# Shifted token chunks by transfer, and query norms applied inside the exponential

**Profile.** One profiled execution on the slowest core, in us unless ns is written; L12 is line 12 of the kernel. 1 busy time (PEld: TensorE's weight loads), 2 busy tenths in 40 slices (PEclk: granted clock), 3 DMA queues, 4 the chain that ended last, 5 costly groups with the idle time before them and its releaser, 6 DMA issues. The chain is left out here.

```text
span 1035.6 us, 21351 instructions
## 1 busy us (share of the span) xinstructions
PE 904.3 (87%) x8423; PEld 688.2 (66%) x8423; DVE 695.2 (67%) x1080; ACT 625.4 (60%) x1360; POOL 503.7 (49%) x265
## 2 busy tenths in 40 slices
PE   3898998989679999999997998699999999979872
PEld 2555555646368888888775675588788888756551
DVE  2644535353479988898872454898888988724775
ACT  0233333333168788887874774687888887767550
POOL 0500001050266667766750554766767666505663
PEclk9799999999879999999998998899999999999995
DMA  7200000000011111111110000111111111100001
GB/s 251 58 2 21 1 1 21 1 1 1 0 32 33 33 33 38 37 33 33 33 43 1 1 1 0 32 33 33 33 33 39 37 33 33 34 10 1 22 21 41
DMA packets 26349, 29.56 MB, mean 29 GB/s; under 512 B 5986, under 2 KB 17164, under 8 KB 25996
## 3 DMA queue, kind: packets, MB, share of 16 engines
q1 hardware_dynamic: 24076, 25.32, 9.9%
q10 hardware_dynamic: 2176, 2.88, 0.8%
HBM read 9.05 MB, written 2.10 MB: 11 GB/s over the span
## 5 line engine op out<-in xcount | busy, mean ns | idle before, releaser
L928 POOL TENSOR_TENSOR qkr<-rc,rs 128x1024 f32<-128x1024 f32 x64 | 152.0, 2376 | 123.9 <-DVE qkn L1053 113.1
L930 POOL TENSOR_TENSOR rn<-ss,mhalf 128x16 f32<-128x16 f32 x64 | 186.3, 2911 | 41.3 <-DVE ss L1073 40.8
L966 ACT ACTIVATE prb<-ps,nmx 128x128 f32<-128x128 f32 x512 | 138.8, 391 | 0.0
L958 ACT ACTIVATE pT<-ps 128x512 f32<-128x512 f32 x128 | 77.6, 606 | 69.5 <-PE ps L1102 69.5
L1093 PE MATMUL ps<-wqkv_main,hT_rest 128*128 128x512 f32 x192 | 91.2, 475 | 14.7 <-ACT sq L998 10.0
L1039 DVE TENSOR_TENSOR rc<-ps,tcos 128x1024 f32<-128x1024 f32 x64 | 78.4, 1224 | 36.8 <-PE ps L1095 36.7
L1028 DVE TENSOR_REDUCE nmx<-ps 128x4 f32<-128x512 f32 x128 | 82.5, 686 | 24.9 <-PE ps L1126 24.9
L1102 PE MATMUL ps<-ident,prb 128*128 128x128 f32 x512 | 84.1, 288 | 14.8 <-ACT oT L980 13.9
L1053 DVE TENSOR_TENSOR qkn<-qkr,rn 128x1024 f32<-128x1024 f32 x64 | 85.7, 1340 | 5.8 <-POOL rn L930 5.6
L347 ACT ACTIVATE prob<-ps,nmax 128x128 f32<-128x128 f32 (+7 forms) x32 | 23.7, 741 | 98.0 <-DVE nmax L434 98.0
L296 POOL TENSOR_TENSOR yrs<-yvar,mhalf 128x4 f32<-128x4 f32 x8 | 8.1, 1007 | 153.8 <-DVE yvar L426 153.8
(11 more groups left out here) (166 smaller groups left out, 2152.7 us busy)
## 6 DMA issues: line engine op xcount, KB each, us to landing
VA<-VB SPq DMA_DIRECT2D x128, 130.0 KB, 2.3
out<-VB SPq DMA_DIRECT2D x8, 256.0 KB, 2.3
rel<-in_c_rel ACTq DMA_DIRECT2D x1, 1536.0 KB, 8.0
wqkv<-in_L_ffn_wqkv SPq DMA_DIRECT2D x2, 768.0 KB, 4.2
xin<-in_L_attn_x SPq DMA_DIRECT2D x3, 512.0 KB, 4.0
rot<-in_c_rot SPq DMA_DIRECT2D x1, 1024.0 KB
w<-in_L_ffn_w SPq DMA_DIRECT2D x2, 341.0 KB
xin<-in_L_attn_x ACTq DMA_DIRECT2D x1, 512.0 KB, 4.6
```

Source lines behind the costliest of these rows:

```text
L928: nc.gpsimd.tensor_tensor(qkr[:], rc[:], rs[:], ALU.add).then_inc(add_r, 1)
L930: nc.gpsimd.tensor_tensor(rn16[:, j % 2, :], ss16[:, j % 2, :], mhalf[:], ALU.pow).then_inc(rn_r, 1)
L966: last = nc.scalar.activation(prb[:, j % 2, k, :], ps[:, BS + f, h * P:(h + 1) * P], ACT.Exp, bias=nmx[:, k:k + 1])
```

**Timings so far.**

| what | value |
|---|---|
| time, median of 3 runs (lowest to highest) | 1034.78 us (1034.17 to 1034.8) |
| the profiled execution's own time | 1037.4 us |
| its span in the profile | 1035.6 us |
| TensorE matmul busy | 904.3 us (87%) |
| TensorE weight load busy | 688.2 us (66%) |
| VectorE busy | 695.2 us (67%) |
| ScalarE busy | 625.4 us (60%) |
| GpSimd busy | 503.7 us (49%) |
| granted TensorE clock, mean | 0.954 of full |

**Computes.**

```python
def shift_token(t):
    t1, t2 = jnp.split(t, 2, axis=-1)
    t2 = jnp.pad(t2, ((0, 0), (1, 0), (0, 0)))[:, :-1]
    return jnp.concatenate([t1, t2], axis=-1)

def _layer(x, wqkv, qs, ksc, wo, lg, lb, w1, b1, w2, b2):
    h = shift_token(x)
    q, k, v = jnp.split(h @ wqkv, 3, axis=-1)      # then split into heads
    q = l2norm(q) * qs
    k = l2norm(k) * ksc
    q, k = rotary_xpos(q, k)
    o = local_attention(q, k, v)                    # masked softmax(8 q k) v
    x = x + o @ wo
    h = shift_token(x)
    h = layer_norm(h) * lg + lb
    a, g = jnp.split(h @ w1 + b1, 2, axis=-1)
    return x + (a * gelu(g)) @ w2 + b2

x = layernorm(x + attention(x))
x = layernorm(x + ffn(x))                           # ffn: two times _layer
```

**Modification.** The two halves of a shifted chunk are no longer copied by ScalarE; SyncE starts two transfers from SBUF to SBUF for a chunk, two chunks ahead, into a buffer hT that is now double and lives through the whole kernel. To make room, wqkv and rot are staged in the half of XS that is unused in the first part; the zeros in its first column are written later. ScalarE still makes hT_main.

Queries are transposed unscaled. VectorE multiplies the keys alone by their inverse norms (128x512 in place of 128x1024). The inverse query norm becomes the per-partition scale of the exponential, and one further VectorE operation of 128x8 multiplies the negated maxima by it to make the bias. Both halves of the heads wait for it. qkr holds queries three deep, rn16 four deep. The value added outside the window is -1e24 instead of -1e30.

```diff
@@ SyncE
+            def shifted(c):
+                g, b, o = l * B * NC + c, l * B + c // NC, c % NC * CH
+                sp.wait_ge(x_r, FIRST + g + 1)
+                if g >= 2:
+                    sp.wait_ge(h_r, FIRST + g - 1)
+                sp.dma_start(hT[0:D // 2, g % 2, :], XS[0:D // 2, b, 1 + o:1 + o + CH]).then_inc(hs_r[g % 2], 16)
+                sp.dma_start(hT[D // 2:D, g % 2, :], XS[D // 2:D, b, o:o + CH]).then_inc(hs_r[g % 2], 16)
+
+            shifted(0)
+            shifted(1)
             for b in range(0, B):
                 for t in range(NT):
+                    if t % TC == 1 and b * NC + t // TC + 2 < B * NC:
+                        shifted(b * NC + t // TC + 2)
                     sp.wait_ge(v_r, cnt(b, t, 1, 1))
@@ GpSimd
-                        pool.wait_ge(qkn_r, cnt(b, j))
-                    nc.gpsimd.tensor_tensor(qkr[:], rc[:], rs[:], ALU.add).then_inc(add_r, 1)
+                        pool.wait_ge(kn_r, cnt(b, j))
+                    if due(cnt(b, j - 2)):
+                        pool.wait_ge(tq_mm, cnt(b, j - 2))
+                    q = tile(b, j) % 3
+                    nc.gpsimd.tensor_tensor(qkr[:, q:4:3 - q, :], rc[:], rs[:], ALU.add).then_inc(add_r, 1)
                     pool.wait_ge(ssr, cnt(b, j, 1, 1))
-                    nc.gpsimd.tensor_tensor(rn16[:, j % 2, :], ss16[:, j % 2, :], mhalf[:], ALU.pow).then_inc(rn_r, 1)
+                    if due(cnt(b, j - 3)):
+                        pool.wait_ge(e_r, cnt(b, j - 3, 2))
+                    nc.gpsimd.tensor_tensor(rn16[:, j % 4, :], ss16[:, j % 2, :], mhalf[:], ALU.pow).then_inc(rn_r, 1)
@@ ScalarE
-                nc.scalar.activation(hT[lo[0]:lo[1]].unsqueeze(1),
-                                     XS[lo[0]:lo[1], bass.ds(src, 1), 1 + c * CH:1 + (c + 1) * CH], ACT.Copy).then_inc(hs_r, 1)
-                nc.scalar.activation(hT[up[0]:up[1]].unsqueeze(1),
-                                     XS[up[0]:up[1], bass.ds(src, 1), c * CH:(c + 1) * CH], ACT.Copy).then_inc(hs_r, 1)
-                act.wait_ge(hs_r, chunk(b, t, 2, 2))
-                nc.scalar.activation(hT_main[:, c, :], hT[:], ACT.Copy).then_inc(hm_r, 1)
+                nc.scalar.activation(hT_main[:, g % 2, :], hT[:, g % 2, :], ACT.Copy).then_inc(hm_r, 1)
...
             def exps(b, j):
+                act.wait_ge(sh_r, cnt(b, j, 1, 1))
                 for f in range(2):
-                    act.wait_ge(mx_r, cnt(b, j, 2, f + 1))
                     for h in range(4):
-                        k = 4 * f + h
+                        k, head = 4 * f + h, 2 * h + f
                         last = nc.scalar.activation(prb[:, j % 2, k, :], ps[:, BS + f, h * P:(h + 1) * P], ACT.Exp,
-                                                    bias=nmx[:, k:k + 1])
+                                                    bias=shift[:, k:k + 1], scale=rn16[:, j % 4, head:head + 1])
@@ VectorE
+                dve.wait_ge(mx_r, cnt(b, j, 2, 2))
+                dve.wait_ge(rn_r, cnt(b, j, 1, 1))
+                nc.vector.tensor_tensor(shift[:].rearrange("p (f h) -> p f h", f=2), nmx[:].rearrange("p (f h) -> p f h", f=2),
+                                        rn16[:, j % 4, 0:H].rearrange("p (h f) -> p f h", f=2), ALU.mult).then_inc(sh_r, 1)
...
-                    nc.vector.tensor_tensor(qkn[:, j % 2].rearrange("p a (h d) -> p (a h) d", h=H),
-                                            qkr[:].rearrange("p a (h d) -> p (a h) d", h=H),
-                                            rn16[:, j % 2, :].unsqueeze(2).to_broadcast([P, 16, DH]),
-                                            ALU.mult).then_inc(qkn_r, 1)
+                    if due(cnt(b, j - 1)):
+                        dve.wait_ge(tk_mm, cnt(b, j - 1))
+                    scaled_keys(nc.vector, b, j)
@@ TensorE
-                    pe.wait_ge(qkn_r, cnt(b, j, 1, 1))
+                    pe.wait_ge(add_r, cnt(b, j, 1, 1))
...
-                    for qk, done in ((0, tq_mm), (1, tk_mm)):
+                    for qk, done, src in ((0, tq_mm, qkr[:, tile(b, j) % 3, :]), (1, tk_mm, kn[:, j % 2, :])):
+                        if qk:
+                            pe.wait_ge(kn_r, cnt(b, j, 1, 1))
```

More of the change, by code:

```diff
@@ L31 @@
 MASKED = -1e30
+OUTSIDE = -1e24
 QUADS = [(i, q) for i in range(NT) for q in range((i + 4) // 4)]
@@ L40 @@
     "qk_done", "v_done", "squares_ready", "V_ready", "sumsq_ready", "sumsq_own", "rnorm_ready",
-    "shifted_ready", "shifted_main_ready", "cos_part_ready", "sin_part_ready", "rotated_ready", "qk_ready", "qT_done", "kT_done", "qT_ready",
-    "kT_ready", "win_scores_done", "win_max_ready", "win_exp_ready", "win_pT_done",
+    "shifted_main_ready", "cos_part_ready", "sin_part_ready", "rotated_ready", "keys_ready", "qT_done", "kT_done", "qT_ready",
+    "kT_ready", "win_scores_done", "win_max_ready", "win_shift_ready", "win_exp_ready", "win_pT_done",
     "win_pT_ready", "win_pv_done", "win_inv_ready", "win_out_ready", "oT_done", "oT_ready", "wo_done",
@@ L49 @@
     *(f"VA_{side}_copied_{n}" for side in ("own", "before") for n in range(4)),
+    "shifted_0", "shifted_1",
 )
@@ L86, in constants @@
     m0 = np.where((i < W) & (j >= W), False, m)
-    masks = np.stack([np.where(a, 0.0, MASKED) for a in (m0, m)], 0).reshape(2, 2, W, P)
+    masks = np.stack([np.where(a, 0.0, OUTSIDE) for a in (m0, m)], 0).reshape(2, 2, W, P)
     masks = np.tile(masks.transpose(2, 0, 1, 3), (2, 1, 1, 1)).astype(f)
@@ L110, in build @@
         XS = sb("XS", [P, 2 * B, T + 1])
+        hT = sb("hT", [P, 2, CH])
         ident = sb("ident", [P, P])
@@ L136, in build @@
         sa.__enter__()
-        wqkv = sb("wqkv", [P, 3 * INNER], stack=sa)
+        staging = XS[:, B:2 * B, :].rearrange("p b t -> p (b t)")
+        wqkv = staging[:, 0:3 * INNER]
+        rot = staging[:, 3 * INNER:3 * INNER + NT * 4 * DH].rearrange("p (t a d) -> p t a d", a=4, d=DH)
         w1 = sb("w1", [P, L, 2 * HID], stack=sa)
@@ L151, in build @@
         vecs = sb("vecs", [P, 3], stack=sa)
-        rot = sb("rot", [P, NT, 4, DH], stack=sa)
         qks = sb("qks", [P, L, 2, DH], stack=sa)
@@ L202, in build @@
         ]
-        later_loads = [(rot[:], a["c_rot"]), (wqkv[:], a["L0_ffn_wqkv"][0])]
+        later_loads = [(rot, a["c_rot"]), (wqkv, a["L0_ffn_wqkv"][0])]
         for l in range(L):
@@ L236, in _ @@
             def _(pool):
-                nc.gpsimd.memset(XS[:, :, 0:1], 0.0).then_inc(s_init, 1)
+                nc.gpsimd.memset(XS[:, 0:B, 0:1], 0.0).then_inc(s_init, 1)
                 nc.gpsimd.memset(mhalf[:], -0.5).then_inc(s_init, 1)
@@ L283, in _ @@
                 sp.wait_ge(q_split, 1)
-                sp.dma_start(wqkv[:], a["L0_ffn_wqkv"][1]).then_inc(s_rest, 16)
+                sp.dma_start(wqkv, a["L0_ffn_wqkv"][1]).then_inc(s_rest, 16)
                 for b in range(2, B):
@@ L312, in prepare @@
                     pool.wait_ge(s_w1, l + 1)
-                    parts = [(wqkv[:], wqkv_main[:, l, :], wqkv_rest[:, l, :]), (w1[:, l, :], w1_main[:, l, :], w1_rest[:, l, :]),
+                    parts = [(wqkv, wqkv_main[:, l, :], wqkv_rest[:, l, :]), (w1[:, l, :], w1_main[:, l, :], w1_rest[:, l, :]),
                              (w2[:, l, 0:2, :], w2_main[:, l, 0:2, :], w2_rest[:, l, 0:2, :])]
@@ L327, in _ @@
                 prepare(1)
+                pool.wait_ge(q_split, 6)
+                nc.gpsimd.memset(XS[:, B:2 * B, 0:1], 0.0).then_inc(s_init, 1)
+                pool.wait_ge(s_init, 4)
                 batch(B - 1, False)
@@ L715, in build, with ffn @@
                 ffn(nc, block, sem, counted, lambda name, shape, dt=F32, stack=None: sb(name, shape, dt, stack or sf),
-                    ps, XS, ident, identb, centre, mean1, mhalf, masksb, wqkv_main, wqkv_rest, wo, w1_main, w1_rest,
+                    ps, XS, hT, ident, identb, centre, mean1, mhalf, masksb, wqkv_main, wqkv_rest, wo, w1_main, w1_rest,
                     w2_main, w2_rest, c1, b2, tcos, tsin, x_r, out)
-def ffn(nc, block, sem, counted, sb, ps, XS, ident, identb, centre, mean1, mhalf, masksb, wqkv_main, wqkv_rest, wo,
+def ffn(nc, block, sem, counted, sb, ps, XS, hT, ident, identb, centre, mean1, mhalf, masksb, wqkv_main, wqkv_rest, wo,
         w1_main, w1_rest, w2_main, w2_rest, c1, b2, tcos, tsin, x_r, out):
@@ L732, in ffn @@
     with ExitStack() as turn:
-        hT = sb("hT", [P, CH], stack=turn)
         hT_main = sb("hT_main", [P, 2, CH], F32R, turn)
@@ L737, in ffn @@
         ss16 = sb("ss16", [P, 2, 16], stack=turn)
-        rn16 = sb("rn16", [P, 2, 16], stack=turn)
+        rn16 = sb("rn16", [P, 4, 16], stack=turn)
         rc = sb("rc", [P, 2, CH], stack=turn)
         rs = sb("rs", [P, 2, CH], stack=turn)
-        qkr = sb("qkr", [P, 2, CH], stack=turn)
-        qkn = sb("qkn", [P, 2, 2, CH], stack=turn)
+        qkr = sb("qkr", [P, 4, CH], stack=turn)
+        kn = sb("kn", [P, 2, CH], stack=turn)
         prb = sb("prb", [P, 2, H, P], stack=turn)
         nmx = sb("nmx", [P, H], stack=turn)
```

(32 more changed lines are left out.)

**Predicted.** The prediction took TensorE to set the pace in the steady attention steps. Removing 12.5 of its 13.9 us of waits for oT gave 1034.8 - 12.5 = 1022.3, so 1022 us, range 1016 to 1031.

**Effect.** Change in run time: +0.71%.

| | before | after |
|---|---|---|
| median of 8 runs each | 1035.74 us (1034.17 to 1040.87) | 1043.90 us (1038.66 to 1047.89) |
| ratio | | 1.0071, 95% interval 1.0046 to 1.0097 |
| span of the profiled execution | 1035.6 us | 1039.8 us |

A forecast was written before the change was run, and what follows sets the result against it.

The forecast's parts named there:

- The two ScalarE copies of a chunk delay oT: In the one step in four that prepares a chunk, TensorE's 1.0 us wait for oT goes, 12.5 of 13.9 us won.
- The transfers land in time and disturb nothing: SyncE issues the transfers a chunk ahead; they should land long before use, with latency showing only at the first start.
- The 1 us that I took as lost at the first start: At the first start the transfers' latency costs some 1 us, which shorter VectorE work in the filling steps may give back.
- A tile takes about 8.2 us: From 740 to 880 us, 17 tiles take 140 us, about 8.2 us each; ScalarE works 6.7 us per tile.
- the way to the other side: Each exponential on ScalarE 0.15 us dearer, about 7.9 us per tile, oT late every step: 1036 to 1040 us; chance slower 0.07.
- The price of the scale operand: Exponentials on ScalarE take a scale per partition; the sum charged nothing, only the slower case supposed 0.15 us more each.
- The small multiply costs 0.2 us on VectorE: One added VectorE operation per tile, estimated at roughly 0.2 us, counted as nothing because VectorE is not what ends last.
- Relieving VectorE of half the scaling brings nothing: VectorE gets back about half of 1340 ns per tile, 0.67 us, less roughly 0.2 us; counted as nothing.

**Why the prediction was wrong.**

The prediction was 1022 us (1016 to 1031), faster; the kernel took 1043.9 us, slower by 0.7%. The main cause: the change puts two small costs, a scale operand on the exponentials and a small VectorE multiply, on two paths that had only 0.2 and 0.45 us of slack per tile, and each by itself uses up the whole gain of the transfers. The table gives the times, and beside them 58 steps of the two layers' attention that ran at the full granted clock in every profiled execution (a step is the time from one tile's addition into the residual to the next one's).

| kernel | time, us | 58 steps, us |
|---|---|---|
| before | 1035.7 to 1036.6 | 467.64 |
| before, with the transfers alone | 1018.7 | 454.76 |
| changed, with neither the scale operand nor the multiply | 1015.6 | 454.18 |
| changed, with the scale operand alone | 1036.4 | 471.58 |
| changed, with the multiply alone, nobody waiting for it | 1036.7 | 471.17 |
| changed, with the multiply alone, the exponentials waiting for it | 1037.7 | 471.07 |
| changed | 1043.9 | 473.18 |

In the steps the transfers win 12.9 us, and either cost alone takes 17 us and both together 19. They do not add up; the first three of four steps took in the changed kernel (8.12, 8.02, 8.75 us) about the longer of what they took with one cost alone (8.12, 7.91, 8.75 with the multiply, 8.02, 8.04, 8.51 with the operand), as where a step is held by the later of two waits. The medians show 21 or 22 us for each alone and 28 together. Part of that last figure goes with the clock: the median of the mean granted clocks was 0.953 in the changed kernel's executions and 0.958 to 0.962 in those with one cost alone.

- **The two ScalarE copies of a chunk delay oT (ScalarE's copy of the transposed attention output), and TensorE waits 13.9 us for it; with transfers this goes.** Right. With the transfers alone the wait was 1.4 us, four tiles took 31.51 us in place of 32.63, and TensorE had no idle time left over twenty tiles. I took 12.5 us as won; the 58 steps fell by 12.9 us. The medians differ by more, 1018.7 us against 1036.6, and no run shows where the other 5 us come from; that the number falls short of them is no error of the mechanism, as far as is known.
- **The transfers land in time and disturb nothing.** Right: 2.3 us from issue to landing, issued some 40 us ahead in the steady part, and with the transfers alone plain steps stayed at 7.85 us. The 1 us that I took as lost at the first start didn't show as a wait: with the transfers alone ScalarE took up the first chunk of either layer, as all others, without standing for it.
- **A tile takes about 8.2 us and ScalarE, with 6.7 us of work in it, has room.** This is the step that failed. 8.2 us is a mean; plain steps took 7.85 us, and the room of an engine is not its idle time but its slack in the loop of waits that it stands in. That loop runs from TensorE's value projection over ScalarE's copy of the values, the eight exponentials and oT back to TensorE. Where neither cost was there, ScalarE waited 0.45 us for TensorE before oT in a plain step. With the scale operand an exponential took 478 ns in place of 390, 0.70 us per tile, and that wait was gone. The excess of 0.25 us is, nearly, what was measured: plain steps went from 7.85 to 8.03 us. I had named this as the way to the other side, and priced it at 0.15 us per exponential before it would hurt. At 0.09 us it already did. The sum for that way was off too: 0.2 us in 64 steps on top of 1022.3 us gives 1035, not the 1036 to 1040 that I wrote, and the kernel took more than either.
- **The price of the scale operand was left open.** An exponential of 128x128 took 391 ns with a bias operand alone and 474 to 478 ns with a scale operand too, also when that held ones in the otherwise unchanged kernel, which then took 1058.4 us. The loop above turns the forecast with it: 0.25 us in each of 58 steps is an estimate of 14.5 us, more than the 12.5 us won. The Trainium skill, page "ScalarE: Activation LUTs", section "What ACT_TABLE_LOAD costs", says that each such pointer operand adds about 93 ns; the traces here show 83 to 88.
- **The small multiply costs 0.2 us on VectorE, which is not what ends last, so it counts as nothing.** Failed as well. It stands between the maxima and the output scaling, for which TensorE waits once per tile. Without the multiply the scaling ended 0.27 us before the transposes of its result started (453.56 and 453.83), and where TensorE waits for it they start 0.06 us behind it: some 0.2 us of room. With the multiply and no scale operand it takes 0.17 us where it runs freely, 0.35 us in another step, and 1.01 us in a chunk's step, 0.45 us in the mean (0.30 in the changed kernel). In a chunk's step hT_rest on GpSimd delays the scaling of the keys (1.35 us instead of 0.68), that delays GpSimd's addition, and the addition then overlaps the multiply, which ends with it (466.31 and 466.29). With the multiply on VectorE and nobody waiting for its result, the kernel lost the same 21 us: the time on VectorE does it, not the later start of the exponentials.
- **Relieving VectorE of half the scaling brings nothing.** Right, though the relief itself was over-sized: I took 0.67 us less 0.2, and the scaling fell from 1340 to 854 ns with 301 ns for the multiply, 0.19 us per tile. What it is worth: keys alone in place of queries and keys, both without the two costs, gave 0.9781 and 0.9825 of the time before, with overlapping intervals.

That the multiply waits for GpSimd is read from ends that coincide: with the multiply alone and nobody waiting for it, 35 of 64 took longer than 0.17 us, and all 35 ended 0.02 to 0.03 us behind GpSimd's addition. No run took the overlap away. By the Trainium skill, page "SBUF — State Buffer", section "SBUF: two separate sides", a VectorE operation with two inputs in SBUF and a GpSimd operation that reads SBUF exclude each other for the whole instruction. The traces agree: the multiply of two SBUF operands waits, the scaling of the keys, also two SBUF operands, took 1.35 in place of 0.68 us beside GpSimd's hT_rest, while the maxima, which read PSUM, took the same 1.29 us for a pair in every step, the addition running beside them. How much of the 21 us is the waiting and how much the plain 0.17 us, which by itself is no more than the 0.2 us of room, stays open.

**What to carry to other kernels.**

Before adding work to an engine that is "only 80% busy", follow the loop that the work joins and read its slack from the waits of one plain step, not from busy time or from a mean over unlike steps. Here eight instructions that got 0.09 us longer, where the slack was 0.45 us, cost 2% of the kernel, and so did a single one that was priced at 0.2 us and took 0.17 to 1.01, where it was 0.2 us. When a change carries two ideas, time each alone: here the transfers gained 1.75% alone, and the other half gave back all of that and more.

**What the runs showed that I had not expected.**

- A VectorE operation of 128x8 took from 0.17 to about 1.0 us in the steady part; in each case that took longer its end coincided with that of GpSimd's addition.
- TensorE's busy time can rise where it waits for others. Over twenty tiles it was busy 158.0 us before, 157.6 with the transfers alone and 161.4 in the changed kernel, for the same matmuls. The idle time before weight loads tells more: behind the output scaling it went from 5.1 to 26.0 us, while that of the matmuls themselves showed 4.5 and 5.5 us.
- ScalarE's copies right behind the exponentials became longer where these had the scale operand: oT took 594 ns in the mean before, 631 after, 645 with the operand and no multiply, and 598 with neither. I have no reason for it that a run shows.
- The time of an execution goes with its granted clock: of eight runs of the changed one the fastest, 1038.66 us, had a mean of 0.963, the slowest, 1047.89 us, 0.951.
